# Score masks written by ScalarE instead of TensorE, and a new order of work in the stack loop

## The edit

The masks of a group are written into its two score banks by two ScalarE copies, and scores waits for them. One matmul per bank ahead of each stack writes a mask once. The lists of TensorE, ScalarE, VectorE and GpSimd are put in another order. The scales of a layer are loaded in the last step of the layer before, and GpSimd makes a step's tables at the end of the step before instead of in the step. The diff, cut to its core:

```diff
@@ SyncE, stack
+                def scales(ahead, l, u):
+                    sp.wait_ge(S["tab"], upto(u, 4))
+                    for k, n in enumerate(("L0_ffn_q_scale", "L0_ffn_k_scale")):
+                        sp.dma_start(qks[:, k, :], w[n][ahead:, :][bass.ds(l, 1), :].to_broadcast([P, DH])).then_inc(S["qs_ld"], 16)
...
-                    sp.wait_ge(S["tab"], upto(u - 1, 4))
-                    for k, n in enumerate(("L0_ffn_q_scale", "L0_ffn_k_scale")):
...
+                    if first:
+                        scales(0, l, u - 1)
...
+                        if k == WINDOWS - 1 and not last:
+                            scales(1, l, u + k)
                         spread((u + k) * 2, u + k, k % 2, 0)
@@ GpSimd, step
-                    if has(0):
-                        tables(W(0), window(b, 0), layer(p, b, 0))
...
+                    if has(-1):
+                        tables(W(-1), window(b, -1), layer(p, b, -1))
@@ TensorE
-            def masks(before, w_):
-
-                for k in range(2):
-                    pe.wait_ge(S["sub"], upto(before, 2, k + 1))
-                    pe.matmul(SB[k][:, :].rearrange("p (m k) -> p m k", k=DH), ident_bf[:, :],
-                              mask_bf[:, bass.ds(w_, 1), :].to_broadcast([P, 8, DH]), start=True, stop=True)
-
             def scores(n, g):
                 pe.wait_ge(S["evq"], upto(n, 2))
                 pe.wait_ge(S["evk"], upto(n, 2))
+                pe.wait_ge(S["mask"], upto(n, 2))
@@ TensorE, step
                     if has(1):
+                        project(T(1, 1), 1, 3, None)
+                        scores(T(0, 1), 0)
                         project(T(1, 1), 1, 4, None)
-                        scores(T(0, 1), 0)
-                    if has(0):
-                        project(T(0, 0), 0, 0, lay[0])
                     if has(2):
                         o_transposes(T(1, 2), 1, T(0, 1))
...
                         variance(W(3), T(1, 2))
+                    if has(0):
+                        project(T(0, 0), 0, 0, lay[0])
+                        project(T(0, 0), 0, 1, lay[0])
                     if has(2):
                         output(W(2), T(1, 2), lay[2])
+                    if has(0):
+                        project(T(0, 0), 0, 2, lay[0])
                     if has(1):
                         p_transposes(T(0, 1), 0, T(1, 2))
...
-                    if has(0):
-                        project(T(0, 0), 0, 1, lay[0])
-                    if has(1):
-                        masks(T(0, 1), window(b, 1))
-                    if has(0):
-                        project(T(0, 0), 0, 2, lay[0])
...
                     if has(1):
+                        scores(T(1, 1), 1)
                         o_transposes(T(0, 1), 0, T(1, 1))
-                        scores(T(1, 1), 1)
-                    if has(0):
+                    if has(0):
+                        project(T(0, 0), 0, 5, lay[0])
                         project(T(0, 0), 0, 4, lay[0])
@@ ScalarE
+            def masks(n, before, w_):
+
+                for k in range(2):
+                    act.wait_ge(S["sub"], upto(before, 2, k + 1))
+                    act.sem_inc(S["mask_go"], 1)
+                    act.activation(SB[k][:, :].rearrange("p (m k) -> p m k", k=DH),
+                                   mask_bf[:, bass.ds(w_, 1), :].to_broadcast([P, 8, DH]), ACT.Copy).then_inc(S["mask"], 1)
@@ ScalarE, step
                     if has(1):
+                        masks(T(1, 1), T(0, 1), window(b, 1))
+                        root(T(1, 1), 1, 1)
                         exponentials(T(0, 1), 0)
...
+                        square(T(1, 0), 2)
+                        masks(T(0, 0), T(1, 1), window(b, 0))
+                        take_q(T(0, 0))
+                        take_k(T(0, 0), 0, window(b, 0) % 2)
```

More of the change, by code:

```diff
@@ L186, in macaron @@
             ln_mean ln_cen ln_sqd ln_ss ln_ve ln_rs ln_dg ln_bc y_ready x_done
-            qk0 qk1 qk2 qk3 qk4 qk5 trq trk trp tro sc_go sc pv_go pv out mean var bc gate up down
+            qk0 qk1 qk2 qk3 qk4 qk5 trq trk trp tro mask mask_go mask_on sc_go sc pv_go pv out mean var bc gate up down
             sq0 sq1 sq2 sq3 xst evq evk evp evo vev4 vev5 exp ln0 ln1 rt0 rt1 lsq gelu
@@ L314, in stack, with whole_layer @@
             def stack(p, N0, xb):
-                def whole_layer(l, first):
+                def scales(ahead, l, u):
+                    sp.wait_ge(S["tab"], upto(u, 4))
+                    for k, n in enumerate(("L0_ffn_q_scale", "L0_ffn_k_scale")):
+                        sp.dma_start(qks[:, k, :], w[n][ahead:, :][bass.ds(l, 1), :].to_broadcast([P, DH])).then_inc(S["qs_ld"], 16)
+                def whole_layer(l, first=False, last=False):
                     u = l * WINDOWS + p * STEPS
-                    sp.wait_ge(S["tab"], upto(u - 1, 4))
-                    for k, n in enumerate(("L0_ffn_q_scale", "L0_ffn_k_scale")):
-                        sp.dma_start(qks[:, k, :], w[n][bass.ds(l, 1), :].to_broadcast([P, DH])).then_inc(S["qs_ld"], 16)
+                    if first:
+                        scales(0, l, u - 1)
                     for c in range(3):
@@ L348, in whole_layer @@
                             sp.dma_start(lnp[:, 2:3], w["L0_ffn_b2"][bass.ds(l, 1), :].rearrange("a p -> p a")).then_inc(S["b2_ld"], 16)
-                whole_layer(0, True)
-                with sp.Fori(1, DEPTH) as l:
-                    whole_layer(l, False)
+                whole_layer(0, first=True)
+                with sp.Fori(1, DEPTH - 1) as l:
+                    whole_layer(l)
+                whole_layer(DEPTH - 1, last=True)
                 u = (p + 1) * STEPS
@@ L402, in guard @@
             def guard(n, g, k):
+                gp.wait_ge(S[f"ss{2 * k}"], upto(n))
                 gp.wait_ge(S[f"ss{2 * k + 1}"], upto(n))
@@ L444, in stack @@
                 gp.wait_ge(S["tabs_ld"], 16)
+                tables(p * STEPS, 0, p * DEPTH)
                 def step(B, b, has):
@@ L448, in step @@
                     if has(1):
+                        add(T(0, 1), 0, 0)
+                        add(T(0, 1), 0, 3)
+                        guard(T(0, 1), 0, 0)
+                        add(T(0, 1), 0, 2)
+                        guard(T(0, 1), 0, 1)
+                        normalise(T(0, 1), 0, 0)
+                        normalise(T(0, 1), 0, 1)
+                        add(T(1, 1), 1, 0)
                         add(T(1, 1), 1, 1)
+                        guard(T(1, 1), 1, 0)
                         add(T(1, 1), 1, 2)
-                        guard(T(1, 1), 1, 0)
+                        add(T(1, 1), 1, 3)
                         guard(T(1, 1), 1, 1)
-                    if has(0):
-                        tables(W(0), window(b, 0), layer(p, b, 0))
                     if has(3):
@@ L457, in step @@
                     if has(1):
-                        add(T(1, 1), 1, 3)
                         normalise(T(1, 1), 1, 0)
@@ L461, in step @@
                     if has(0):
-                        guard(T(0, 0), 0, 0)
                         add(T(0, 0), 0, 1)
[L464 to L470, removed]
+                    if has(-1):
+                        tables(W(-1), window(b, -1), layer(p, b, -1))
                 every_step(gp, p, step)
@@ L529, in project @@
                     pe.wait_ge(S["xst"], upto(n, 3))
-                if g == 0 and c % 2 == 0:
+                if g == 0 and c in (0, 2, 5):
                     pe.wait_ge(S[f"wq{c // 2}"], lay * 16 + 16)
@@ L776, in stack @@
             def stack(p, N0, xb):
+                for k in range(2):
+                    last = pe.matmul(SB[k][:, :].rearrange("p (m k) -> p m k", k=DH), ident_bf[:, :],
+                                     mask_bf[:, 0:1, :].to_broadcast([P, 8, DH]), start=True, stop=True)
+                last.then_inc(S["mask_on"], 1)
                 norm(N0, lambda b: batch(b, X), x_ready(xb))
@@ L800, in step @@
                         widen(W(3))
-                    if has(0):
-                        project(T(0, 0), 0, 1, lay[0])
-                    if has(1):
-                        masks(T(0, 1), window(b, 1))
-                    if has(0):
-                        project(T(0, 0), 0, 2, lay[0])
                     if has(1):
                         q_transposes(T(1, 1), 1, T(0, 1))
+                    if has(0):
+                        project(T(0, 0), 0, 3, lay[0])
+                    if has(1):
                         pe.wait_ge(S["resid"], upto(W(2)))
@@ L811, in step @@
                         values(T(0, 1), 0, W(1))
-                    if has(0):
-                        project(T(0, 0), 0, 3, lay[0])
-                    if has(1):
                         k_transposes(T(1, 1), 1)
@@ L827, in step @@
                     if has(0):
-                        project(T(0, 0), 0, 5, lay[0])
+                        project(T(1, 0), 1, 0, None)
                     if has(2):
@@ L831, in step @@
```

(70 more changed lines are left out.)

## What the kernel has to compute

```python
for i in range(DEPTH):                                        # 6 layers
    x = attn_layer(shift_tokens(x), Wqkv[i], q_scale[i], k_scale[i], Wo[i]) + x
    x = ffn_layer(shift_tokens(x), ln_g[i], ln_b[i], W1[i], b1[i], W2[i], b2[i]) + x
# attn_layer
q, k, v = split(x @ Wqkv)
q = l2norm(q) * qs;  k = l2norm(k) * ksc                      # scales of the layer
q = q * cos * scale + rotate_half(q) * sin * scale            # rotary tables
k = k * cos / scale + rotate_half(k) * sin / scale
sim = einsum(q, [previous window's k, own k]) * QK_SCALE      # windows of 32 tokens
sim = where(mask, -max, sim)
out = softmax(sim) @ [previous v, own v]
return out @ Wo
```

## Where the time went without the edit

| | before |
|---|---|
| time, median of 3 runs | 4351.21 us (4345.77 to 4356.26) |
| profiled execution | 4339.34 us, span 4337.5 us |
| granted TensorE clock, mean | 0.976 |
| busy share: TensorE, its weight loads | 94%, 66% |
| busy share: VectorE, ScalarE, GpSimd | 80%, 64%, 54% |
| chain that ended last | TensorE 82%, issue 11%, VectorE 3% |
| of it the mask matmuls (L576) | 2% |
| of it the transfer of the projection weights | 1% |

### One profiled run, no edit

How to read it: one execution, slowest core, us unless ns; L and a number is a source line. 1 busy time by engine, 2 the same in 40 slices (tenths; PEclk the granted TensorE clock), 3 DMA queues, 4 the chain that set the end, 5 groups by cost and what they waited for, 6 DMA issues and landing times.

```text
span 4337.5 us, 169062 instructions
## 1 busy us (share of the span) xinstructions
PE 4058.8 (94%) x65453; PEld 2857.8 (66%) x65453; DVE 3466.1 (80%) x6465; ACT 2794.3 (64%) x6381; POOL 2339.0 (54%) x3577
## 2 busy tenths in 40 slices
PE   7999999999999997788799999999999999879998
PEld 4777777777777775555467777777777777635554
DVE  6888888888888885666688888888888888745554
ACT  4777777777776774455467777776777776526653
POOL 5767776767776762000376777676777676500000
PEclk9999999999999998899899999999999999989999
DMA  2111111111111111000011111112111111100000
GB/s 68 39 44 39 34 49 36 47 39 32 51 34 46 41 29 31 0 0 0 10 46 37 46 33 45 39 34 54 29 48 39 30 53 34 31 0 0 0 0 10
DMA packets 122193, 138.79 MB, mean 32 GB/s; under 512 B 44156, under 2 KB 66552, under 8 KB 121976
## 3 DMA queue, kind: packets, MB, share of 16 engines
q1 hardware_dynamic: 122104, 137.59, 12.4%
HBM read 35.76 MB, written 1.05 MB: 8 GB/s over the span
## 4 chain that ended last, share of the span: by engine, by line
PE 82%; issue 11%; DVE 3%; SPq 1%; DMA 1%; ACT 1%; POOL 1%; DVEq 0%; ACTq 0%; POOLq 0%
PE QB L536 23%; PE TB L542 15%; PE OB L613 8%; PE OB L637 6%; PE OB L602 6%; PE SB L587 6%; PE OB L748 3%; PE OB L656 3%; PE SB L576 2%; PE SB L759 2%; DMA wqkv<-L_ffn_Wqkv 1%; SPq L311 1%; PE QB L737 1%; PE TB L737 1%; PE OB L632 1%
## 5 line engine op out<-in xcount | busy, mean ns | idle before, releaser
L536 PE MATMUL QB<-wqkv,xst 128*128 128x512 f32 x2304 | 1179.4, 608 | 31.9 <-DVE t L1143 12.7
L400 POOL TENSOR_TENSOR t<-t 128x512 f32<-128x512 f32 x768 | 982.5, 1284 | 112.2 <-DVE t L1143 112.0
L423 POOL TENSOR_TENSOR t<-t,rn 128x1024 f32<-128x1024 f32 x384 | 739.8, 1927 | 30.0
L1140 DVE TENSOR_TENSOR t<-QB,rot 128x512 f32<-128x512 f32 x768 | 525.9, 685 | 48.2 <-ACT sq L898 44.2
L536 PEld LDWEIGHTS QB<-wqkv,xst 128*128 128x128 f32 x2304 | 391.7, 190 | 204.9 <-issue 68.3
L1143 DVE TENSOR_TENSOR t<-QB,rot 128x512 f32<-128x512 f32 x768 | 523.1, 681 | 1.6 <-POOL t L400 1.6
L898 ACT ACTIVATE sq<-QB 128x512 f32<-128x512 f32 x768 | 456.1, 594 | 88.8 <-PE QB L536 59.6
L1151 DVE TENSOR_REDUCE ss<-sq 128x8 f32<-128x512 f32 x768 | 511.0, 676 | 0.0
L542 PEld LDWEIGHTS TB<-ident,t 128*128 128x128 f32 x3072 | 351.8, 141 | 164.1 <-issue 151.5
L542 PE MATMUL TB<-ident,t 128*128 128x128 f32 x3072 | 403.9, 274 | 3.6 <-POOL t L423 1.4
L613 PE MATMUL OB<-oT,wo 128*128 128x256 f32 x1536 | 359.4, 387 | 0.3
(11 more groups left out here) (186 smaller groups left out, 7747.1 us busy)
## 6 DMA issues: line engine op xcount, KB each, us to landing
vj<-xs SPq DMA_DIRECT2D x1536, 64.0 KB, 2.0
wqkv<-L_ffn_Wqkv SPq DMA_DIRECT2D x36, 512.0 KB, 4.7
wo<-L_ffn_Wo SPq DMA_DIRECT2D x12, 512.0 KB, 4.2
w<-L_ffn_W SPq DMA_DIRECT2D x12, 341.0 KB, 3.0
w<-L_ffn_W SPq DMA_DIRECT2D x12, 128.0 KB
xs<-L_attn_x SPq DMA_DIRECT2D x8, 128.0 KB, 3.7
tabs<-rotary SPq DMA_DIRECT2D x1, 1024.0 KB, 6.9
out<-xs SPq DMA_DIRECT2D x8, 128.0 KB, 2.5
```

What stands on the lines that cost most here:

```text
L400: gp.tensor_tensor(t1[:, g, c, :], t1[:, g, c, :], t2[:, c % 2, :], ALU.add).then_inc(S[f"add{c}"], 1)
L423: gp.tensor_tensor(t, t, r1.unsqueeze(2).to_broadcast([P, 16, DH]), ALU.mult).then_inc(S["kn" if k else "qn"], 1)
L536: pe.matmul(QB[c % 2][:, :], xst[:, g, :], wqkv[:, BATCH * c:BATCH * c + BATCH], start=True, stop=True).then_inc(S[f"qk{c}"], 1)
L1140: dve.tensor_tensor(t1[:, g, c, :].rearrange("p (h d) -> p h d", d=DH), QB[c % 2][:, :].rearrange("p (h d) -> p h d", d=DH), cos.to_broadc ...
```

## A guess before measuring

The prediction took TensorE, busy 33.62 of a 34.00 us step, to bound the stack loops. Savings of 83 us (masks), 23 us (slack) and 7 us (layer boundaries) made 113 us: 4351 - 113 = 4238 us, range 4190 to 4285.

## On the chip

Change in run time: -1.6%.

The change makes the kernel faster: 4277.8 us (4274.51 to 4281.46) against 4348.49 us before, ratio 0.9837 with a 95% interval of 0.9818 to 0.9857. That is 71 us, inside the range, but 113 us were forecast. The profiled execution took 4281.46 us.

What follows compares the result with a forecast made beforehand.

Steps and rivals of the forecast that it cites:

- 96 steps x 0.86 us = 83 us from the masks: In each stack step, taking four mask matmuls off TensorE's chain saves 0.86 us, 83 us over 96 steps.
- 23 us of slack recovered: In each stack step, the new order recovers 0.24 us of the 0.38 us TensorE is not busy, 23 us.
- the forecast 1.10: Forecast shortening of a stack step in us: 0.86 from the masks plus 0.24 from slack.
- 7 us at the layer boundaries: At ten new layers, scales issued earlier and the projection later take back about 0.7 us each, 7 us.
- The way to the other side: ScalarE's copies ahead of the exponentials delay each group's transposes by 0.9 us: about 4440 us; chance of slower 0.08.

## Looking back

### Why the prediction was right in direction and range, and too large in size

**The main cause.** The kernel is 71 us faster (4277.8 us for 4348.5 us, ratio 0.9837) because the four mask matmuls left TensorE, 0.86 us of its chain in a step, in an order of work in which TensorE's list sets the step: its one wait there, a pause of 0.47 us before the gate matmuls of the feed-forward, is as long with the mask matmuls as without. In the orders tried it takes both. With the new order and the masks still on TensorE the kernel took 4354.8 us (ratio 1.0027 to the kernel before, 34.17 to 34.22 us a step). With the masks moved and the old order it took 4368.0 us (1.0055, 34.48 us a step) or, with the copies in better places, 4324.4 us (0.9962, 33.85 us). Only together they give 0.9837 and 33.32 us. Between the new order without and with the move lie 0.85 to 0.90 us a step (34.17 and 34.22 less 33.32), the full price of the mask matmuls; in time that is 77 us between the medians (4354.8 - 4277.8) and (1.0027 - 0.9837) x 4348 = 83 us by the ratios.

**"96 steps x 0.86 us = 83 us from the masks."** The size was right for the order that the change uses, the reason only half so. The prediction said that what leaves TensorE's queue shortens the step, since TensorE was busy for 33.62 of 34.00 us, as long as no other engine's order of work makes it wait. In the old order one did: with the mask matmuls gone and ScalarE off the chain, 0.15 of the 0.86 us came through. VectorE's list had run almost level with TensorE's: its division, at the end of a stretch without a gap, releases the gate matmuls, and the pause there rose from 0.29 to 0.57 us. With three VectorE copies moved from in front of that division to behind it, 40 us below the kernel before were reached instead of 16, TensorE's wait for VectorE turned up 10 us later in the step, and the chain of waits went round through all the engines: GpSimd had 23% of it, TensorE 22%, VectorE 19%, ScalarE 7%. So VectorE's and GpSimd's lists, which the prediction had only as 30.41 and 24.08 us of work, were part of a second limit close behind TensorE's. In the new order it is off the chain, which is TensorE's for 83% and VectorE's for 2%, and VectorE waits 0.58 us for TensorE before this division. Which of the four reordered lists brings that about was not tested.

**TensorE's busy time hid this.** When 0.86 us of matmuls went in the old order, the busy time fell only from 33.62 to 33.21 us, because other matmuls then stood longer in the trace: values for 1.71 us and the last feed-forward matmuls for 1.51 us, which in the kernel before stood as

```profile
710.53 1.55 PE OB L602 x91
...
723.91 1.30 PE OB L656 x6
```

A step that is 99% busy can contain waiting. The Trainium skill, "Perfetto Trace Analysis", section "Identifying the Most-Contended Engine", says that matmul busy share is not a good measure of how close a kernel is to its roofline, because pipelined matmuls look smaller in the trace. That the share misleads shows here too, but the other way: the matmuls that were left looked larger, and 0.86 us of work less made 0.41 us of busy time less.

**"23 us of slack recovered."** This step failed, and its sign was wrong. The new order alone made a step 0.2 us longer in the first stack (34.22 for 34.00) and 0.04 us in the second (34.17 for 34.13). Part of it can be named: the fourth projection had moved ahead of the values matmuls, so that only 1.02 us of transposes were left to cover VectorE's division of 1.29 us, and the pause before the gates was 0.47 us. With that projection put back behind values the pause went, the step fell from 33.32 to 32.91 us, and the kernel took 4247.6 us (ratio 0.9775). That step is 1.09 us shorter than the kernel before's, almost the forecast 1.10: the slack was there to be had, but not in the order that the change uses.

**"7 us at the layer boundaries."** Nearly right, in part by luck: the ten boundary steps were 9.0 us longer in all than their neighbours, and none is now, but the 7 us were reckoned from one of them, 0.6 us longer, and the ten lie between 0.23 and 3.6 us. With the scales loaded ahead as the only change the excess vanished too, so the later place of the projection was not needed. Two small transfers on SyncE's queue had held back the projection weights: these were issued 1.1 us later, and took 4.7 us (median) to land where they took 3.6 us with the scales ahead.

**What the sum left out.** The pipeline fills more slowly. The first output projection came at 97.87 us instead of 90.48 us, and in the second stack 85.5 us after its first statistics matmul instead of 73.9 us: 19 us once, not counted at all. Why it fills more slowly was not traced. The ledger by the traces: 83 + 9 - 12 (the order's 0.2 and 0.04 us in 48 steps each) - 19 = 61 us, against 58 us between the two profiled spans and 71 us between the medians. The difference of these two was not traced to a cause; the runs before scatter over 15 us. In 25 later runs, made for the experiments, the kernel before had medians of 4340.8 to 4342.6 us, and against these the kernel after is 63 to 65 us faster, which is nearer to the ledger. That the measured time lies inside the range owes something to the range's width, for a term of the wrong sign and one left out cost about 54 us between them (23 + 12 + 19).

**The way to the other side.** The prediction named ScalarE's copies in front of the exponentials as the strongest danger. In the change they hide: ScalarE has 1% of the chain of waits. A danger of this kind was real in the old order, with the copies behind the exponentials and in front of the eviction of the probabilities: there a step became 34.48 us and ScalarE had 9% of the chain. That ScalarE had 9.7 us free in a step (34.00 - 24.33) said nothing about the place where the copies stood.

### What to carry to other kernels

In this kernel, work taken off the fullest engine paid in full only in the order of work in which no chain through the other engines ran level with it. Before counting such work in full, look at the stretch behind it for an engine whose timeline has no gap and whose result the fullest engine needs next. For work moved to an engine with free time, ask at which wait of that engine it is put: with the same copies the kernel was 25 us slower in front of one eviction and 16 us faster in front of another. In a pipelined loop, price the filling of the pipeline apart from the step.

### What the runs showed of the hardware

A VectorE copy of 64x8 floats took 1243 ns (median) in the kernel before, though the copy of 64x248 ahead of it took 288 ns; in the kernel after it took 292 ns. GpSimd's timeline beside it, kernel before (the copy ran from 711.63 us for 1.24 us):

```profile
711.21 0.29 POOL L406 TENSOR_SCALAR rn<-ss 128x16 f32<-128x16 f32 x1
711.48 2.59 POOL L400 TENSOR_TENSOR t<-t 128x512 f32<-128x512 f32 x2
```

The copy ended at 712.87 us, about when the first of these two additions did (711.48 + 1.3 us). With the three copies moved behind the fourth rotation it was the 64x248 copy that met such an addition and took 1.24 us, and the 64x8 copy took 0.17 us. So in these runs a short copy that met an addition of GpSimd took about as long as the addition, and a new order moved nearly 1 us of VectorE time (30.41 to 29.44 us in a step) with the same copies to do. The Trainium skill, "SBUF — State Buffer", section "Who interferes with whom", says that VectorE in the modes that use two ports, which a copy can enter, and GpSimd lock each other out of a shared pair of ports for a whole instruction; these rows agree, though no run shows which mode a copy ran in.
